# Half of the first pass's mask elements made on ScalarE by two rectifier steps instead of on VectorE

### What does this kernel compute?

```python
h = jnp.maximum(_layernorm(x, axis=-1), 0.0)
# layer 0, per head: q from h, k = x2, v given
scores = jnp.einsum('hnd,hmd->hnm', q, k)            # q scaled by 64 ** -0.5
scores = jnp.where(adj > 0, scores, NEG_FILL)        # adj: 4096 x 4096 int32, of 0 and 1
attn = jax.nn.softmax(scores, axis=-1)
x = x + einsum('hnm,hmd->hnd', attn, v)              # heads side by side
# layer 1: additive attention with the same adj, then x + its output
```

### Which lines change?

VectorE now makes one half (the first two of four 128 x 1024 blocks) of a tile's mask. ScalarE makes the other two blocks, each in two steps: Relu of the int32 adjacency into the bf16 mask, then Relu(2^53 - 2^53 x) in place. The two pairs of steps are placed behind the unit's exponential 1 (around the copy of the output) and behind exponential 3. ScalarE's program walks four units to a loop with a separate part for the first pass, as VectorE's does. Semaphores for both halves are counted anew; the loads of adjacency, the stores of masks and the first tile of a group now wait on both engines. A constant column of 2^53 is added.

```diff
+        def mask_ready(eng, u):
...
-            def make_mask(u, half):
...
-                nc.vector.tensor_scalar(mask[:, slot, 4 * sub:4 * sub + 4, :][:, two], adj_sb[:, sub, two], 0, FAR,
+            def make_mask(u):
...
+                nc.vector.tensor_scalar(mask[:, slot, 4 * sub:4 * sub + 2, :], adj_sb[:, sub, 0:2], 0, FAR,
                                         ALU.is_le, ALU.mult).then_inc(s["conv"], 1)
...
-                        dve.wait_ge(s["conv"], u.at(2, 4))
+                        dve.wait_ge(s["conv"], u.at(1, 2))
+                        if u.fixed != 0:
+                            dve.wait_ge(s["far"], u.at(2, 0))
...
-                    if r >= 2:
-                        make_mask(u, r - 2)
+                    if r == 2:
+                        make_mask(u)
...
+            def edges(u, i):
...
+                slot = mask_ready(act, u)
...
+                nc.scalar.activation(mask[:, slot, 4 * sub + 2 + i, :], adj_sb[:, sub, 2 + i], ACT.Relu)                    .then_inc(s["edges"], 1)
+
+            def far(u, i):
...
+                act.wait_ge(s["edges"], u.at(2, i + 1))
+                m = mask[:, slot, 4 * sub + 2 + i, :]
+                nc.scalar.activation(m, m, ACT.Relu, bias=far_sb[:], scale=-FAR).then_inc(s["far"], 1)
 
             def body(u):
                 exp(u, -1, 6)
...
                 exp(u, 0, 1)
+                edges(u, 0)
                 copy_o(u)
+                far(u, 0)
                 exp(u, 0, 2)
                 copy_out(u, 1)
                 exp(u, 0, 3)
+                edges(u, 1)
+                far(u, 1)
                 exp(u, 0, 4)
                 exp(u, 0, 5)
 
-            walk(act, body, 2)
+            walk(act, body, 4, made=True)
```

More of the change, by code:

```diff
@@ L361, in attend0 @@
     UP = 2 * GROUPS
-    stack2, stack4 = stacks
+    stack2, stack4, far_sb = stacks
     with ExitStack() as ctx:
@@ L381, in attend0 @@
             "scores", "masked", "top", "max", "exp", "flipped", "turned", "evac", "pv", "o_copied", "den", "o_turned",
-            "sums", "added", "conv", "passed_pe", "passed_dve", "passed_pool")}
+            "sums", "added", "conv", "edges", "far", "passed_sp", "passed_pe", "passed_dve", "passed_pool")}
         q_in = [sem(f"b_q_in{i}") for i in range(2)]
@@ L425, in first_masks @@
                 nc.vector.tensor_scalar(mask[:, 0, 4 * sub:4 * sub + 4, :], adj_sb[:, sub], 0, FAR, ALU.is_le,
-                                        ALU.mult).then_inc(s["conv"], 2)
+                                        ALU.mult).then_inc(s["conv"], 1)
         late_q = mask[:, 1].rearrange("p g c -> p (g c)").bitcast(F32).rearrange("p (t d) -> p t d", d=D)
@@ L452, in walk @@
                 body(Unit(w - w % n, w % n))
+        def mask_ready(eng, u):
+            sub = u.j % 2
+            if u.fixed is not None:
+                g = u.fixed // 2 + 1
+                if g >= GROUPS:
+                    return None
+                slot = g % 2
+                if u.fixed == 0:
+                    for r in range(4):
+                        eng.wait_ge(q_out[r], 32)
+                eng.wait_ge(adj_in[sub], 16 * (g + 1))
+                if g >= 2:
+                    eng.wait_ge(mask_out[slot], 128 * (g // 2))
+                return slot
+            if u.made:
+                slot = (u.j // 2 + 1) % 2
+                eng.wait_ge(adj_in[sub], u.loop * 8 + (16 * (u.j // 2 + 2)))
+                eng.wait_ge(mask_out[slot], u.loop * 32 + 128 * (u.j // 2))
+                return slot
+            return None
         def pair_of(u):
@@ L465, in store_masks @@
             def store_masks(g, slot):
-                sp.wait_ge(s["conv"], g * 4 + 4)
+                sp.wait_ge(s["conv"], g * 2 + 2)
+                sp.sem_inc(s["passed_sp"], 1)
+                if not (isinstance(g, int) and g == 0):
+                    sp.wait_ge(s["far"], g * 4)
                 for sub in range(SUB):
@@ L497, in step @@
                 if more_adj:
-                    sp.wait_ge(s["conv"], g * 4 + 6)
+                    sp.wait_ge(s["conv"], g * 2 + 3)
+                    sp.sem_inc(s["passed_sp"], 1)
+                    sp.wait_ge(s["edges"], g * 4 + 2)
                     load_adj(sp, g * 2 + 4, 0)
@@ L515, in step @@
                 if more_adj:
-                    sp.wait_ge(s["conv"], g * 4 + 8)
+                    sp.wait_ge(s["conv"], g * 2 + 4)
+                    sp.sem_inc(s["passed_sp"], 1)
+                    sp.wait_ge(s["edges"], g * 4 + 4)
                     load_adj(sp, g * 2 + 5, 1)
@@ L522, in _ @@
             for sub in range(SUB):
-                sp.wait_ge(s["conv"], 2 * sub + 2)
+                sp.wait_ge(s["conv"], sub + 1)
                 load_adj(sp, 2 + sub, sub)
@@ L692, in _ @@
         def _(dve):
-            def make_mask(u, half):
[L695 to L711, removed]
+            def make_mask(u):
+                sub = u.j % 2
+                slot = mask_ready(dve, u)
+                if slot is None:
                     return
-                nc.vector.tensor_scalar(mask[:, slot, 4 * sub:4 * sub + 4, :][:, two], adj_sb[:, sub, two], 0, FAR,
+                nc.vector.tensor_scalar(mask[:, slot, 4 * sub:4 * sub + 2, :], adj_sb[:, sub, 0:2], 0, FAR,
                                         ALU.is_le, ALU.mult).then_inc(s["conv"], 1)
@@ L795, in copy_o @@
                     act.wait_ge(s["o_turned"], u.at(1, -3))
-                nc.scalar.activation(o_sb[:, u.j, :], o_ps[:, u.j, 0:SUB * P], ACT.Copy).then_inc(s["o_copied"], 1)
+                nc.scalar.activation(o_sb[:, u.j % 2, :], o_ps[:, u.j % 2, 0:SUB * P], ACT.Copy).then_inc(s["o_copied"], 1)
+            def edges(u, i):
+                sub = u.j % 2
+                slot = mask_ready(act, u)
+                if slot is None:
+                    return
+                nc.scalar.activation(mask[:, slot, 4 * sub + 2 + i, :], adj_sb[:, sub, 2 + i], ACT.Relu)                    .then_inc(s["edges"], 1)
+            def far(u, i):
+                sub = u.j % 2
+                slot = mask_ready(act, u)
+                if slot is None:
+                    return
+                act.wait_ge(s["edges"], u.at(2, i + 1))
+                m = mask[:, slot, 4 * sub + 2 + i, :]
+                nc.scalar.activation(m, m, ACT.Relu, bias=far_sb[:], scale=-FAR).then_inc(s["far"], 1)
             def body(u):
@@ L1156, in graph_layers @@
         stack4 = ctx.enter_context(nc.sbuf_tensor("stack4", [P, 32], F32))
+        far_sb = ctx.enter_context(nc.sbuf_tensor("far", [P, 1], F32))
         f2 = ctx.enter_context(nc.sbuf_tensor("f2", [P, V_ALL], F32))
@@ L1176, in _ @@
                     n += 1
+                nc.gpsimd.memset(far_sb[:], FAR).then_inc(made, 1)
+                n += 1
                 pool.wait_ge(made, n)
@@ L1208, in graph_layers @@
             attend0(nc, x, x1_dram, v_sb, mask, early, early_loads, adj, keys, values, q_dram, mask_dram, idp,
-                    (stack2, stack4), sem)
+                    (stack2, stack4, far_sb), sem)
             prepare1(nc, x1_dram, early, early_in, w_sb, w_in, a, v1_dram, v_sb, f1_dram, part_dram, f2, idp, sem,
```

### What did one profiled run look like?

One profiled execution on the slowest core, in us unless ns is written; L12 is line 12 of the kernel. 1 busy time (PEld: TensorE's weight loads), 2 busy tenths in 40 slices (PEclk: granted clock), 3 DMA queues, 4 the chain that ended last, 5 costly groups with the idle time before them and its releaser, 6 DMA issues. The chain is left out here.

```text
span 4882.6 us, 140298 instructions
## 1 busy us (share of the span) xinstructions
PE 4719.6 (97%) x46594; PEld 2730.8 (56%) x46594; DVE 4620.8 (95%) x5400; ACT 3709.3 (76%) x5774; POOL 1247.2 (26%) x5134
## 2 busy tenths in 40 slices
PE   6999999999999999999897999999999999999999
PEld 3444444444444444444444666666666666666666
DVE  8999999999999999999788999999999999999998
ACT  4555566666666666666536999999999999999998
POOL 2555555555555555555300000000000000000000
PEclk9999999999999999999998999999999999999999
DMA  8555552232432334323232111322123111232120
GB/s 320 184 168 168 170 149 68 68 83 65 114 70 68 83 73 105 71 67 83 77 127 112 67 69 58 136 77 77 58 76 137 63 72 58 75 138 77 58 74 27
DMA packets 257482, 474.78 MB, mean 97 GB/s; under 512 B 52064, under 2 KB 150880, under 8 KB 232848
## 3 DMA queue, kind: packets, MB, share of 16 engines
q1 hardware_dynamic: 257424, 474.07, 31.3%
HBM read 406.42 MB, written 67.57 MB: 97 GB/s over the span
## 5 line engine op out<-in xcount | busy, mean ns | idle before, releaser
L779 ACT ACTIVATE b_z<-b_z,b_nm 128x1024 f32<-128x1024 f32 x1024 | 1168.9, 1142 | 689.3 <-POOLq L576 688.4
L730 DVE CUSTOM_DVE_ANT_0 b_z<-b_s_ps,mask 128x1024 f32<-128x1024 f32 x1024 | 1206.1, 1214 | 150.3 <-PE b_s_ps L599 149.0
L1113 ACT ACTIVATE d_z<-d_z,d_mx 128x1024 f32<-128x1024 f32 x1024 | 1173.9, 1146 | 106.3 <-DVE d_mx L1063 106.3
L980 PE MATMUL d_t_ps<-ident,d_z 128*128 128x128 f32 x8192 | 1035.7, 277 | 34.0 <-ACT d_pt L1133 27.0
L1133 ACT ACTIVATE d_pt<-d_t_ps 128x1024 f32<-128x1024 f32 x1024 | 1041.4, 1017 | 32.3 <-PE d_t_ps L980 32.3
L599 PE MATMUL b_s_ps<-b_k,b_q 64*32 64x512 f32 x16384 | 1023.5, 599 | 25.0 <-DVE b_mx L730 15.0
L980 PEld LDWEIGHTS d_t_ps<-ident,d_z 128*128 128x128 f32 x8192 | 885.3, 141 | 240.4 <-issue 174.6
L996 PE MATMUL d_o_ps<-d_pt,v 128*64 128x256 f32 x8192 | 997.8, 385 | 0.2 <-ACT d_pt L1133 0.2
L742 DVE STREAM_TRANSPOSE b_z<-b_z 128x1536 f32<-128x1536 f32 x512 | 908.2, 1774 | 4.4 <-ACT b_z L779 4.4
L1045 DVE SCALAR_TENSOR_TENSOR d_z<-d_f_low,f,d_f_bc 128x3072 f32<-128x3072 f32 x256 | 874.4, 3416 | 1.9 <-DMA d_f_low<-f 1.9
L1063 DVE CUSTOM_DVE_ANT_0 d_z<-d_z,mask,d_mx 128x3072 f32<-128x3072 f32 x256 | 873.9, 3414 | 0.2 <-DVE d_z L1045 0.2
(11 more groups left out here) (88 smaller groups left out, 2924.8 us busy)
## 6 DMA issues: line engine op xcount, KB each, us to landing
mask<-masks SPq DMA_DIRECT2D x128, 1024.0 KB, 6.7
mask<-masks SPq DMA_DIRECT2D x384, 256.0 KB, 6.5
b_adj<-in_adj SPq DMA_DIRECT2D x32, 2048.0 KB, 7.9
masks<-mask SPq DMA_DIRECT2D x128, 256.0 KB, 4.0
b_q<-queries SPq DMA_DIRECT2D x256, 64.0 KB, 2.2
d_f_bc<-f SPq DMA_DIRECT2D x8, 2048.0 KB, 7.0
d_f_low<-f SPq DMA_DIRECT2D x8, 1536.0 KB, 10.8
b_k<-in_keys SPq DMA_DIRECT2D x8, 1024.0 KB, 5.2
```

Source lines behind the costliest of these rows:

```text
L730: nc.vector.tensor_tensor_reduce(out=z[:, sl, g, :], in0=s_ps[:, bank:bank + 2, :].rearrange("p b n -> p (b n)"), in1=mask[:, slot, g, :], ...
L779: nc.scalar.activation(z[:, sl, g, :], z[:, sl, g, :], ACT.Exp, bias=nm[:, sl, g:g + 1], accum_out=rs[:, sl, g:g + 1]).then_inc(s["exp"], 1)
L980: mm = pe.transpose(t_ps[:, b % 4, (2 * i + sub) * P:(2 * i + sub + 1) * P], z[:, 2 * (u.j % 2) + sub, c * P:(c + 1) * P], ident[0][:])
L1113: nc.scalar.activation(zc, zc, ACT.Exp, bias=mx[:, v8, 1:2], scale=-1.0, accum_out=rs[:, v8, e:e + 1]).then_inc(s["exp"], 1)
```

### How fast was the old version?

| | before |
|---|---|
| time, median of 3 | 4886.14 us |
| time of the profiled execution | 4884.33 us |
| its span | 4882.6 us |
| TensorE busy, whole span | 4719.6 us (97%) |
| VectorE busy | 4620.8 us (95%) |
| ScalarE busy | 3709.3 us (76%) |
| GpSimd busy | 1247.2 us (26%) |
| granted TensorE clock, mean | 0.991 |

### What was predicted before the run?

VectorE and GpSimd together were taken to bound the mask-making stage. Savings of 1.19 us (VectorE) and 0.86 us (GpSimd) put a unit at 18.3 to 18.6 us; 30 units save 26 to 36 us, 28 net: 4858 us, range 4849 to 4878.

### Did it help?

The kernel now needs 0.52% less time.

The changed kernel takes 4858.92 us (median of 5 runs, 4857.93 to 4861.88) against 4885.82 us before (5 runs): 26.9 us less, ratio 0.9948, 95% interval 0.9937 to 0.9959. The profiled execution took 4858.52 us, its span is 4856.7 us.

The account below looks back on a forecast made before the run.

Parts of the forecast that it names:

- the difference to a unit without mask making: From 160 to 640 us: 19.49 us a unit against 17.88 us, mostly VectorE's two mask passes of 1.186 us each.
- VectorE and GpSimd bound the stage together: From 160 to 640 us, both engines limit the unit; GpSimd's chain of maxima has no slack.
- Half of the hold-up: GpSimd's copies beside mask passes: removing one of two passes takes away 0.86 us of about 1.73 us a unit.
- a mask pass 1.19 us: VectorE, while masks are made: the change takes away one of two mask passes, 1.19 us a unit.
- GpSimd's term: GpSimd's copies in the mask-making stretch: half of their hold-up goes, 0.86 us a unit.
- Each ScalarE step: ScalarE's four added rectifier steps of 1024 columns: each estimated at an exponential's 1.15 us, 2.3 us in each of two places.
- Two exponentials: ScalarE behind the new steps, where it waited 1.67 and 2.03 us for GpSimd: they start some 0.5 to 0.8 us late.
- slack absorbs that: Transposes needing the late exponentials seem to have about 0.5 to 0.8 us slack; a longer wait later absorbs the rest.
- 28 us net: Whole kernel: net saving taken from 26 to 36 us over 30 units, giving 4858 us.
- a deduction for the late exponentials: Whole kernel: 28 us taken as net of 26 to 36 us, after the two late ScalarE exponentials; no separate size given.

### Why was the prediction right?

The main cause of the 26.9 us is the hold-up of GpSimd. While the masks are made, GpSimd's chain of maxima, small steps of which each waits for the one before, has no pause, and each VectorE mask pass blocks one small copy of it until the pass ends (1.10 us instead of 0.18 us). A unit (256 rows of one head, eight score passes of VectorE) has twelve such copies. Taking one of its two passes away brought their mean from 324 to 250 ns, so it took 12 x (324 - 250) ns = 0.89 us out of the chain of a unit, and the unit fell by 0.85 us, from 19.49 to 18.64 us; 30 units make 25.5 us. With a second pass put back beside ScalarE's steps the kernel took 4884.77 us; with a block transpose of the same length in its place, which holds up nothing, 4869.11 us. So of the 26.9 us some 15.7 us are the hold-up at equal VectorE time; most of the rest (4869.11 - 4858.92 = 10.2 us) came when VectorE's time went too, since without the hold-up VectorE is the next bound. With both mask passes kept and only GpSimd's chain shortened (six of ten waits in a group left out) the kernel before fell to 4863.79 us, so VectorE's time did not set the pace there. No run took VectorE's time away and kept the hold-up, so what the time alone is worth is not shown.

- *VectorE's two mask passes make up most of the difference to a unit without mask making, and VectorE and GpSimd bound the stage together.* Half right. Two passes are 2.37 us, more than the whole difference of 19.49 - 17.88 = 1.61 us, so VectorE's time does not simply add up to the unit. The chain alone set 19.49 us; VectorE alone, once the chain was shortened with both mask passes kept, allows 18.82 us (4863.79 us). VectorE was the next bound, 0.67 us a unit below, not an equal one.
- *Half of the hold-up is 0.86 us a unit, a mask pass 1.19 us, so the unit falls to between 18.3 and 18.6 us.* The hold-up was the term that counted, and it measured 0.89 us. Of the 1.19 us of VectorE time about 0.3 us a unit turned into a longer wait for scores (12.9 to 21.3 us in 480 us, over some 25 units). The unit came out at the upper end of that range, 18.64 us, as GpSimd's term says.
- *Each ScalarE step takes about 1.15 us.* 1047 ns for the step from int32 and 1144 ns for the one in place.
- *Two exponentials start 0.5 to 0.8 us late behind the new steps, and slack absorbs that.* The lateness was sized wrongly: two steps of 1.15 us less the waits of 1.67 and 2.03 us give 0.63 and 0.27 us, and the trace shows 0.17 and 0.22 us on average. That it is absorbed holds: VectorE's transposes never waited for an exponential, and with ScalarE's steps left out from the third unit on the kernel took 4859.27 us, no faster than with them, although ScalarE then waited 144.8 us for GpSimd in 480 us instead of 48.3 us. A cost of up to some 3 us is not excluded.
- *28 us net, 4858 us.* Measured 26.9 us, 4858.92 us. GpSimd's term alone, 0.86 us x 30 = 26 us, gives this for the reason stated. That the forecast came within 1 us is partly luck: 28 was picked from between 26 and 36 us after a deduction for the late exponentials that was never worked out, and both the upper end, VectorE's 1.19 us, and the deduction were too large. What the prediction did not see is that the changed kernel stays bound by the same chain: with that chain shortened as well, it took 4840.34 us on a second chip (4883.2 us there for the kernel before), and TensorE was busy for 479.48 of 480 us.

The page SBUF — State Buffer of the Trainium skill, section "Who interferes with whom", says that VectorE and GpSimd share one pair of SBUF ports, that a VectorE instruction in a 2-port mode takes the pair for its whole length, and that the one that comes second fully blocks. This trace agrees in the blocking, and no run shows in which mode the mask pass works: the copy that began at 410.05 us in a mask pass ended at 411.02 us, 0.04 us after the pass. The same section of the Trainium skill says that a VectorE instruction with at most one SBUF input and outside these modes does not contend. The trace agrees as far as it goes: a copy that began inside a block transpose, which reads one SBUF tile, took 0.18 us, as it does elsewhere.

### What carries over to other kernels?

An engine with a low share of busy time can set the pace: GpSimd was busy for 26% of the span here, yet each step of its chain waited for the step before, so read what ended its idle time, not its share. Where nearly all of that idle time is put down to its own results, as here, suspect that the chain has no slack and that whatever lengthens one small step of it lengthens the stage; shortening the chain alone tests it. When work leaves an engine, ask which neighbour it was blocking: the gain can be the neighbour's, and a stand-in of the same length that doesn't block tells the two apart. Before moving work off such a chain's neighbour, look whether the chain waits where it need not: leaving out six of ten waits in a group, with the semaphore step behind each, was worth 21.8 us here with no work moved.

### What did the runs show of the hardware that was not expected?

- GpSimd's waits on its own results are nearly as long as its small copies: a copy of 32 x 2 takes 0.18 us and the gap behind it 0.16 us, 0.34 us a link. With the waits between them left out, and the semaphore step behind each, three copies show as 0.65 us in the timeline instead of 0.86 us from the first start to the last end, so a wait left out gains about 0.1 us here, less than the gap of 0.16 us:

```profile
408.19 0.65 POOL L567 COPY b_top<-b_mx 32x2 f32<-32x2 f32 x3 [1.94 <-DVE b_mx L731]
```

- A Relu of 1024 int32 columns into bf16 takes 1047 ns on ScalarE, less than a pass of the same width in place from bf16 with a column as bias (1144 ns). The profile shows four loads of activation tables in either kernel, so placing Relu between exponentials loaded none here.
